# Second attention: sums by head in PSUM, maxima joined by a one-source instruction

**Profiler page.** How to read it: one execution, slowest core, us unless ns; L and a number is a source line. 1 busy time by engine, 2 the same in 40 slices (tenths; PEclk the granted TensorE clock), 3 DMA queues, 4 the chain that set the end, 5 groups by cost and what they waited for, 6 DMA issues and landing times. The chain is left out here.

```text
span 705.1 us, 15444 instructions; the slowest of 8 cores (695.1 to 705.1 us)
## 1 busy us (share of the span) xinstructions
PE 630.9 (89%) x5928; PEld 457.4 (65%) x5928; DVE 549.8 (78%) x1111; ACT 410.8 (58%) x888; POOL 322.4 (46%) x263
## 2 busy tenths in 40 slices
PE   6698999999999999999999999886896678499796
PEld 5456877877877877777777677674465533244395
DVE  6668888888888978988888988677868878777245
ACT  5366766766667667666666676553745325065533
POOL 1354635735735645555456356104914499400010
PEclk9889999999999999999999999999998669699989
DMA  8841221221221321321212212002200130000000
GB/s 246 213 113 25 69 68 33 69 68 31 69 68 28 73 63 22 84 53 32 68 35 65 46 29 50 1 1 65 53 1 8 54 134 2 0 1 2 1 1 16
DMA packets 25675, 36.32 MB, mean 52 GB/s; under 512 B 8129, under 2 KB 13826, under 8 KB 25602
## 3 DMA queue, kind: packets, MB, share of 16 engines
q1 hardware_dynamic: 25602, 35.33, 20.1%
HBM read 18.00 MB, written 0.26 MB: 26 GB/s over the span
## 5 line engine op out<-in xcount | busy, mean ns | idle before, releaser
L531 POOL TENSOR_TENSOR a_swp<-a_swp,a_sin 128x512 f32<-128x512 f32 x60 | 77.1, 1285 | 61.0 <-DMA a_swp<-a_lin 61.0
L982 DVE TENSOR_REDUCE a_nmax<-psum 128x1 f32<-128x1024 f32 (+7 forms) x128 | 95.6, 747 | 3.2 <-PE psum L648 3.2
L833 ACT ACTIVATE a_prob_big<-psum,a_nmax 128x1024 f32<-128x1024 f32 (+1 forms) x64 | 61.0, 953 | 61.1 <-DVE a_nmax L982 59.5
L535 POOL TENSOR_TENSOR a_rope<-a_swp,a_cosd 128x512 f32<-128x512 f32 x60 | 80.3, 1338 | 4.7
L976 DVE TENSOR_TENSOR a_pt_lo_big<-psum,a_pt_hi_big 128x512 f16<-128x512 f32 (+3 forms) x128 | 69.3, 582 | 11.7 <-ACT a_pt_hi_big L827 11.7
L675 PE MATMUL psum<-a_pt_hi_big,a_v_hi 128*128 128x128 f16 x416 | 73.0, 219 | 1.4 <-issue 1.0
L675 PE MATMUL psum<-a_pt_lo_big,a_v_hi 128*128 128x128 f16 x416 | 73.0, 219 | 0.0
L675 PE MATMUL psum<-a_pt_hi_big,a_v_lo 128*128 128x128 f16 x416 | 73.0, 219 | 0.0
L1987 ACT ACTIVATE a_prob<-psum 128x1024 f32<-128x1024 f32 (+3 forms) x64 | 39.3, 652 | 55.3 <-PE psum L1946 36.3
L647 PE MATMUL psum<-a_k_hi,a_q_hi 128*128 128x384 f16 (+1 forms) x192 | 63.2, 329 | 7.6 <-POOL a_q_lo L542 7.6
L542 POOL TENSOR_TENSOR a_q_lo<-a_rope,a_q_hi 128x512 f16<-128x512 f32 x30 | 34.8, 1160 | 71.3 <-ACT a_q_hi L802 71.3
(11 more groups left out here) (284 smaller groups left out, 1942.9 us busy)
## 6 DMA issues: line engine op xcount, KB each, us to landing
a_swp<-a_lin SPq DMA_DIRECT2D x124, 128.0 KB, 2.4
a_w_raw<-in_L_attn_Wqkv_dram SPq DMA_DIRECT2D x16, 384.0 KB, 3.8
a_wo_raw<-in_L_attn_Wo_dram SPq DMA_DIRECT2D x1, 2048.0 KB
f_raw<-in_L_ffn_w_dram SPq DMA_DIRECT2D x2, 704.0 KB, 6.7
x<-in_x_dram SPq DMA_DIRECT2D x2, 512.0 KB, 5.7
a_rope_tab<-in_rope_dram SPq DMA_DIRECT2D x2, 512.0 KB, 6.9
f_raw<-in_L_ffn_w_gate_dram SPq DMA_DIRECT2D x1, 1024.0 KB, 5.7
f_raw<-in_L_ffn_w_up_dram SPq DMA_DIRECT2D x1, 1024.0 KB, 7.8
```

Of the source, the lines that this page charges most:

```text
L531: eng.tensor_tensor(swapped_rows, swapped_rows, sin[:, ch * BANK:(ch + 1) * BANK], ALU.mult).then_inc(sin_done, 1)
L535: eng.tensor_tensor(turned_rows, swapped_rows, times_cos, ALU.add).then_inc(rope_ready, 1)
L833: act.activation(prob[p % 2][:, (p // 2) % 2, 0:BLOCKS[p] * P], scores_row(p), ACT.Exp, bias=nmax[:, b, p:p + 1], accum_out=rowsum[:, b, p ...
L982: dve.tensor_reduce(nmax[:, b, p:p + 1], scores_row(p), AX.X, ALU.max, negate=True).then_inc(max_done, 1)
```

**Timings so far.**

| | before |
|---|---|
| time, median of 3 runs | 707.79 us (705.62 to 708.6) |
| the profiled execution: time, span of its slowest core | 706.94 us, 705.1 us |
| spans of the 8 cores in it | 695.1 to 705.1 us |
| busy: PE, DVE, ACT, POOL | 89%, 78%, 58%, 46% |

**Task.**

```python
x = x + _layernorm(_L0_attn_ref(_layernorm(x, axis=-1), ...), axis=-1)
x = x + _layernorm(_L0_ffn_ref(_layernorm(x, axis=-1), ...), axis=-1)
x = x + _layernorm(_L1_attn_ref(_layernorm(x, axis=-1), ...), axis=-1)
x = x + _layernorm(_L1_ffn_ref(_layernorm(x, axis=-1), ...), axis=-1)

# inside _L1_attn_ref, 32 heads, 8 key/value heads, head width 8
scores = jnp.einsum('bhqd,bhkd->bhqk', q, k) / HEAD_DIM ** 0.5
scores = jnp.where(causal[None, None], scores, -jnp.inf)
probs = jax.nn.softmax(scores, axis=-1)
out = jnp.einsum('bhqk,bhkd->bhqd', probs, v)
```

**Modification.** The maxima are stored with both halves of the keys side by side (`mx` is now `[P, 2, TB, 2]`, filled once with the masked value by GpSimd) and joined by a reduction with one source into a new tile `top`. The sums of the outputs go to PSUM columns of the same work bank that nothing uses, instead of the SBUF tile `o_sum`; so the bank is released only after the multiplication (`att_ready` instead of `sum_ready`).

```diff
-        mx, mrow = sb("mx", [P, 2, 2, TB]), sb("mrow", [TB, 2, P], F16)
+        mx, top, mrow = sb("mx", [P, 2, TB, 2]), sb("top", [P, 2, TB]), sb("mrow", [TB, 2, P], F16)
...
-        o_sum, o_inv = sb("o_sum", [P, 2, 2, J, ONE + 1]), sb("o_inv", [P, 2, 2, J])
+        o_inv = sb("o_inv", [P, 2, 2, J])
+        SUMS_AT = 2 * HD1
...
+        def turned_strips(g, half):
+            return work(("O", g, half)).rearrange("p (j q m) -> p j m q", j=J, m=R)
+        def sums(g, half):
+            return turned_strips(g, half)[:, :, SUMS_AT:SUMS_AT + ONE + 1, 0]
...
-                        pe.wait_ge({"S": scan_done, "M": mrow_ready, "O": sum_ready}[before[0]], COUNT[before])
+                        pe.wait_ge({"S": scan_done, "M": mrow_ready, "O": att_ready}[before[0]], COUNT[before])
...
-                    pe.transpose(work(("M", g, 0))[0:TB, 0:P], mx[:, g % 2, 0, :], c.ident[:, :]).then_inc(m_made, 1)
+                    pe.transpose(work(("M", g, 0))[0:TB, 0:P], top[:, g % 2, :], c.ident[:, :]).then_inc(m_made, 1)
...
             @block.gpsimd
             def _(pool):
+                pool.memset(mx[:, :, :, :], MASKED).then_inc(mx_filled, 1)
...
                     dve.wait_ge(s_made, NS * g + i + 1)
-                    if i == 0:
-                        wait(dve, m_made, g - 1)
+                    if g == 0 and i == 0:
+                        dve.wait_ge(mx_filled, 1)
...
-                        dve.tensor_tensor(mx[:, g % 2, 0, HALF:TB], mx[:, g % 2, 0, HALF:TB], mx[:, g % 2, 1, HALF:TB], ALU.max).then_inc(max_ready, 1)
+                        wait(dve, m_made, g - 1)
+                        dve.tensor_reduce(top[:, g % 2, :], mx[:, g % 2, :, :], AX.X, ALU.max).then_inc(max_ready, 1)
...
-                    dve.tensor_reduce(o_sum[:, g % 2, half, :, :],
-                                      work(("O", g, half)).rearrange("p (j q m) -> p j m q", j=J, m=R)[:, :, 0:ONE + 1, :],
-                                      AX.X, ALU.add).then_inc(sum_ready, 1)
+                    dve.tensor_reduce(sums(g, half), turned_strips(g, half)[:, :, 0:ONE + 1, :], AX.X, ALU.add).then_inc(sum_ready, 1)
...
-                    dve.reciprocal(o_inv[:, g % 2, half, :], o_sum[:, g % 2, half, :, ONE]).then_inc(inv_ready, 1)
+                    dve.reciprocal(o_inv[:, g % 2, half, :], sums(g, half)[:, :, ONE]).then_inc(inv_ready, 1)
...
-                                      o_sum[:, g % 2, half, :, 0:HD1], o_inv[:, g % 2, half, :].unsqueeze(2).broadcast_to([P, J, HD1]),
+                                      sums(g, half)[:, :, 0:HD1], o_inv[:, g % 2, half, :].unsqueeze(2).broadcast_to([P, J, HD1]),
```

More of the change, by code:

```diff
@@ L1879, in attention_1 @@
         max_set = [sem(f"max_set{i}") for i in range(2)]
-        prob_zeroed, early_chosen = sem("prob_zeroed"), sem("early_chosen")
+        prob_zeroed, early_chosen, mx_filled = sem("prob_zeroed"), sem("early_chosen"), sem("mx_filled")
         q_chosen, x_made, exp_done, ctx_made, o_ready, o_made, sum_ready, inv_ready, att_ready = (
@@ L2017, in scan @@
                     dve.wait_ge(s_made, NS * g + i + 1)
-                    if i == 0:
-                        wait(dve, m_made, g - 1)
+                    if g == 0 and i == 0:
+                        dve.wait_ge(mx_filled, 1)
                     col = 0
                     for t, a, e in SC[i]:
-                        last = dve.tensor_reduce(mx[:, g % 2, a // BANK, t:t + 1], work(("S", g, i))[:, col:col + e - a], AX.X, ALU.max)
+                        last = dve.tensor_reduce(mx[:, g % 2, t, a // BANK:a // BANK + 1], work(("S", g, i))[:, col:col + e - a], AX.X, ALU.max)
                         col += e - a
```

**Predicted.** The slowest core bounds the kernel: core 4 drops from 705.1 to about 691.5 us, leaving core 3 slowest at about 696 us; with 1.8 us between time and span added, it predicted 697 us, 8 in 10 between 692 and 702 us.

**Outcome.** Run time went down by 1.5%.

| | before | after |
|---|---|---|
| time, median of 4 runs | 708.09 us (705.62 to 708.6) | 696.88 us (696.42 to 698.18) |
| ratio after to before, 95% interval | | 0.9851 (0.9825 to 0.9878) |
| the profiled execution: time, span of its slowest core | 706.94 us, 705.1 us | 696.42 us, 694.5 us |
| spans of its 8 cores | 695.1 to 705.1 us | 690.0 to 694.5 us |
| DVE busy on the slowest core | 549.8 us | 538.1 us |

The kernel became 1.5% faster, 11.2 us; between the two profiled executions the slowest span fell by 10.6 us.

A forecast was written before the change was run, and what follows sets the result against it.

The forecast's parts named there:

- What I said of the wait: Second attention, core 4: the 12.35 us multiplication waits for an SBUF path GpSimd holds; removing this saves 12.2 us.
- the word "only": Second attention: claim that only VectorE instructions with two SBUF sources start such a wait; the change leaves none in the loop.
- That the slowest core sets the gain: Whole kernel: gain is not 13 us but what separates core 4 from the new slowest core, about 9 to 12 us.
- The term that was mis-sized: core 3: Core 3, taken to have waited 3 to 5 us, was to go from 700.6 to about 696 us.
- the 1 to 2 us for smaller waits and slow restart: Core 4: estimated extra saving on top of the 12.2 us, giving 705.1 to about 691.5 us.
- my new slowest span, 696 us: Forecast span of core 3 after the change, above core 4 at about 691.5 and core 6 at about 692.4 us.
- The 1.8 us that I added: Whole kernel: the profiled execution counted 1.8 us more than its span, so this was added to the forecast span.
- What the change adds: Output's work bank comes free some 0.4 us later, expected hidden; GpSimd's fill of the maxima is small, before the first scan.
- The way to the other side: Group loop: one-source or PSUM-and-SBUF instructions wait too; 12.2 us stay, 0.4 us per 16 outputs; about 714 us; slower: 0.03.

**Why the prediction was right, and which of its steps missed.**

**Main cause.** In the old group loop VectorE had two kinds of tiny instructions with both sources in SBUF, the join of the maxima and the last multiplication. Each can be held while GpSimd works on SBUF, and on core 4, the slowest, one of them waited through the rest of a series of six GpSimd subtractions: 12.35 us for an instruction that otherwise takes 0.19 us, with TensorE idle for 11.37 us behind it. The core spans say that this is the rule: in the traces only cores with a wait of over 11 us span 702 us or more, and in each of 15 further executions the slowest core was at 702.0 us or more, while the median core was at 696.8 us. The change gives the join one source and takes the multiplication's sums from PSUM, and they now take 0.17 and 0.19 us on every core. It went from 708.09 to 696.88 us. Shown from both sides: with the sums alone back in SBUF the kernel took 710.88 us, with the join alone given two SBUF sources again 705.26 us, each with waits of over 11 us in the trace; and with the old VectorE instructions but GpSimd's subtractions set apart by a wait it took 700.14 us, beside 706.75 us for the kernel before on the same chip.

**What I said of the wait: confirmed for the two instructions, wrong in the word "only".** I read the wait as one for an SBUF path that GpSimd holds, started only by VectorE instructions with two SBUF sources. After the change the multiplication with one source in PSUM starts 0.32 us into the series and takes 0.19 us, so which operands the instruction has decides; that a path is what it waits for stays a reading. What the trace alone did not tell is why one wait is 2 us and another 12. The run with the subtractions set apart tells half of it: given a gap, VectorE gets its turn at the next border. Why some waits end at the next border without a gap as well stays open.

The "only" does not hold. The group loop still has VectorE instructions with one tensor source in SBUF, the makers of masked queries (96x1024, f16, times one factor per partition), and they take longer beside GpSimd's work. Timeline of core 2 after the change, the first line a pair that runs while GpSimd is idle (0.48 us each), the other two beside GpSimd:

```profile
557.83 0.88 DVE L1830 TENSOR_SCALAR a_qd<-a_q,masks_raw 96x1024 f16<-96x1024 f16 x2
568.22 0.83 DVE L1830 TENSOR_SCALAR a_qd<-a_q,masks_raw 96x1024 f16<-96x1024 f16 x1
578.97 1.21 DVE L1830 TENSOR_SCALAR a_qd<-a_q,masks_raw 96x1024 f16<-96x1024 f16 x1
```

A plain f16 copy of 32x512 before the loop does the same, 0.28 us with GpSimd idle and up to 1.24 us beside it on that core. The changed kernel loses little by this, as each core has only two such instructions in the loop while GpSimd works, at 0.47 to 1.21 us; with the sums put back one of them took 2.87 us.

The Trainium skill, page "SBUF — State Buffer", section "Who interferes with whom", states that a VectorE instruction with two SBUF inputs contends with a GpSimd instruction that reads SBUF, and that a reduction never does on trn2. This case's traces agree: the waits are those above, and the reduction that joins the maxima took 0.17 us in all 64 cases. In its section "Summary: rules for kernel authors" the page has the later one fully blocked until the first finishes; here one stood until the last of six had finished, 12.35 us, and the measurement decides.

**That the slowest core sets the gain: confirmed.** I said that the slowest core would give back 13 to 14 us, the others 3 to 5 at most, and that the kernel would gain only the difference between core 4 and the new slowest core, 9 to 12 us. It gained 11.2 us. Cores reach the loop up to about 3 us apart, in another order in each execution, so a core is best compared from its first join to its end:

| | first join, end before | length | first join, end after | length | gain | said |
|---|---|---|---|---|---|---|
| core 4 | 567.1, 705.1 us | 138.0 us | 566.8, 690.8 us | 124.0 us | 14.0 us | 13.2 to 14.2 us |
| core 6 | 566.9, 695.5 us | 128.6 us | 568.6, 694.5 us | 125.9 us | 2.7 us | at most 3.1 us |
| core 3 | 569.0, 700.6 us | 131.6 us | 569.6, 694.2 us | 124.6 us | 7.0 us | 3 to 5 us |

**The term that was mis-sized: core 3.** In the kernel before it waited 2.18 us in a join and 1.64, 0.83 and 0.74 us in multiplications; less their own 0.16 and 0.19 us each, that is 4.7 us. But it gained 7.0 us. I had put nothing on top of its waits; the 1 to 2 us for smaller waits and slow restart stood in the sum of core 4 only, where the waits in joins and multiplications came to 13.6 of 14.0 us. The other 2.3 us of core 3 are no fixed price of waiting: core 5 had the same four waits within 0.1 us and gained 4.3 us (129.4 to 125.2 us). The two cores differ in the granted clock in the stretch from 600 to 620 us, 0.83 on core 3 and 0.91 on core 5 before, and 1.00 on both after. That is where the difference may lie; no run isolates it.

So my new slowest span, 696 us, was a little long: in the four executions after the change it was 694.5, 694.9, 695.2 and 696.4 us. The 1.8 us that I added for the difference between time and span hold (1.9 us in the profiled execution of after). Together the two terms make 697.8 us, and I wrote 697; that this lies 0.1 us from the median is closer than the terms are, and partly luck. So is the size of the gain: I worked from an execution of 706.94 us, and the median of the kernel before came out at 708.09 us.

Beside a long wait the granted clock fell further. This is core 5 of the kernel with the sums put back (12.49 us of wait from 598.16 us on), by windows (PEclk is the granted clock as a share of full speed):

```profile
580.00:600.00 20.00, 18.88 (x142) 8.02 (x140) 15.57 (x35) 11.94 (x21) 20.00 (x12) 1.00 0.01 2
600.00:620.00 20.00, 8.62 (x49) 3.92 (x49) 16.31 (x16) 3.11 (x7) 10.60 (x6) 0.66 0.00 0
```

TensorE, the first column of busy time, falls from 18.88 to 8.62 us while it waits for VectorE, and the mean granted clock from 1.00 to 0.66. On core 1 of after the second of these stretches reads 18.99 us and 1.00.

**What the change adds: hidden, as said.** The output's bank is released after the multiplication instead of after the sums, 0.43 us later in the changed kernel. Once GpSimd was done, the copy of the maxima came every 10.26 us on core 4 of before (two groups from 622.76 to 643.28 us); in the changed kernel it comes every 10.26 us on core 1 (592.53, 602.79, 613.05 us), now with GpSimd still at work.

**The way to the other side** was that one-source or PSUM-and-SBUF instructions wait just the same, 714 us. For the join and the multiplication it did not happen: neither exceeded 0.2 us on any core. It did happen, in small, for the f16 instructions with one source that are told of above.

**What to carry to other kernels.**

Look at the maximum and not at the mean of a tiny VectorE instruction; where it is far above the median, see what GpSimd runs at that time, and look on all cores, as the slowest one sets the time. If both sources are in SBUF, take one from PSUM or use a reduction over one source (other one-source forms can be held too: an f16 multiplication by a factor took 0.48 us alone and up to 1.21 us beside GpSimd), and do it for all such tiny instructions of the loop: with one of the two left in, the ratio to the kernel before was 0.998 or 1.005 instead of 0.985. Where VectorE can't be changed, gaps between GpSimd's long instructions gave 0.990 here.

**What the runs showed of the hardware.**

A blocked VectorE instruction may be passed over by many GpSimd instructions in a row: six subtractions of 2.1 us each (waits of 11.28 to 13.83 us in six cases in the traces of three kernels). With each subtraction waiting for the end of the one before, which set their starts 2.27 us apart instead of 2.09 us, no blocked instruction took over 2.48 us. Roundings of GpSimd with one source, 1.0 us each and back to back, held a VectorE instruction for up to 3.15 us, until the fourth had ended.

It does not happen each time. All six such waits began before or during the first subtraction of the series, and of the other waits those that began in a later one ended at the next border, or at the one after it where they began less than 0.1 us ahead of a border. But others that began in the first ended there as well: 0.16 us into it the wait was 2.01 us, 0.11 us into it 12.49 us. What decides between the two is open; no run isolates it.

VectorE instructions with one SBUF source differ: the f16 ones above took 0.47 to 2.87 us beside GpSimd in the changed kernel and in the one with the sums put back, 0.48 us alone, while the reductions of 128x512 from PSUM took 0.67 to 0.69 us either way.
